# Contracting the second-layer bias over 2 rows instead of 128 in a one-core MoE and attention kernel

## The chip, the core and the metric

One core of a Trainium2 chip. Its engines run side by side and are tied by semaphores: TensorE (PE, with its weight loads PEld), VectorE (DVE), ScalarE (ACT), GpSimd (POOL) and SyncE (SP, which here only issues DMAs). The metric is the device time of one execution in microseconds (us), the median of several.

## The reference

x is [4, 512, 128]. One layer adds half of a mixture-of-experts block, then windowed attention, then half of the mixture block again:

```python
def ffn(x):                                   # x normalised, 2048 tokens of 128
    combine = top-2 softmax weights of x_flat @ gate_w.T      # 8 experts
    h = gelu(einsum('th,ehf->tef', x_flat, W1) + b1)          # 128 -> 512
    y = einsum('tef,efh->teh', h, W2) + b2                    # 512 -> 128
    out = einsum('teh,te->th', y, combine)
    sh = gelu(x_flat @ sW1 + sb1)
    return out + sh @ sW2 + sb2
x = x + 0.5 * ffn(layernorm(x))
x = x + attention(layernorm(x))               # 8 heads, 2 kv heads, window 32
x = x + 0.5 * ffn(layernorm(x))
```

The parts that matter here are the terms `+ b2` and `+ sb2`.

## The kernel before

Tokens go in four phases of 1024 (halves of the batch, first mixture block then second). In each phase the router sorts the tokens by expert into 23 tiles of 128 slots, and each tile is a *routed unit*: GpSimd gathers its 128 rows from DRAM with an indirect DMA (`gather`, L502, tile xg), TensorE turns them (L685), ScalarE moves them to xgt (L939), SyncE copies the expert's first weights to w_tile (L434), TensorE makes z with 12 matmuls (L588 to L590, each number split in a high and a low fp16 part), ScalarE applies gelu into h (L882), TensorE makes y with four fp32 matmuls, each of which the trace shows as two (L624), and adds the bias (L627), ScalarE copies y to ysb (L895), and GpSimd scatters it back to DRAM (`give_back`, L510, yd). A phase also has 8 *shared units* for the shared expert, 4 for each block of 512 tokens: L659 to L661 make z, L639 makes y, and the last of the four adds the bias (L644), after which VectorE adds the result to x (L1117).

There are 92 routed units and 32 shared ones, so 92 bias matmuls of 128 columns (L627) and 8 of 512 (L644). The bias comes in through TensorE: the stationary operand is `ones16`, [128, 128] of ones, and the moving one is `wb2`, whose partition 0 holds the high and partition 1 the low fp16 part of all biases. Partitions 2 to 127 are zero: GpSimd clears the whole tile at the start (L540), and SyncE waits for that before the DMA that fills rows 0 and 1 (L397, L398). All matmuls of the two layers contract over 128 rows.

The order of each engine is written out by hand: unit n's first product stands in step n, its second product in step n + 2, and tables of numbers put everything else between them (turning rows, router, attention). GpSimd in step n gives back unit n - 3 and gathers unit n + 8. The router of a phase ends in `positions` (L706, L709) and `tell_slots` (L720) on TensorE, with VectorE between and behind them (L1155 to L1198); its last result, the row numbers, is what the first gather of the phase waits for. Attention has matmuls of other shapes: `scores` adds a mask with two matmuls over 128 rows and 512 columns (L774), and then runs matmuls over 64 rows (64*128 in the trace, L659 to L661 on stage and k_hi). `turn_weights` turns three matrices with fp32 transposes, of which one (L730) has 32 rows.

```python
pe.matmul(to, ones16[:, :], wb2[:, bass.ds(e, 1), :]...)      # L627, behind the four of L624
pool.memset(wb2[:, :, :], 0.0).then_inc(b_cleared, 1)          # L540
```

Of the kernel before, what the change touches and what calls it, by code (L numbers as in the profile page):

```python
# [10 lines left out]
F16 = mybir.dt.float16  # L11
# [3 lines left out]
P = 128  # L15
# [160 lines left out]
def macaron_kernel(nc, x_in, sink_in, wq_in, bq_in, wk_in, bk_in, wv_in, bv_in, wo_in, bo_in,  # L176
                   gate_in, w1_in, b1_in, w2_in, b2_in, sw1_in, sb1_in, sw2_in, sb2_in, out):
    NBLK, BT, D = x_in.shape
    E, _, F = w1_in.shape
    NE = E + 1  # L180
    SHARED = E
    TT = BT // P
# [16 lines left out]
    with ExitStack() as ctx:  # L199
        def sb(name, shape, dt=F32):  # L200
            return ctx.enter_context(nc.sbuf_tensor(name, shape, dt))

        def sem(name):
            return ctx.enter_context(nc.semaphore(name))
# [5 lines left out]
        bd = nc.dram_tensor("bd", (2, NE, D), F16).ap()  # L210
# [16 lines left out]
        w1_tile = sb("w1_tile", [P, WR, WW + FC])  # L227
        sw1 = sb("sw1", [P, 2 * FC, P], F16)
        w2 = sb("w2", [P, NE, FC, D])
        wb2 = sb("wb2", [P, NE, D], F16)  # L230
        b_raw, b_hi, b_lo = sb("b_raw", [NE, D]), sb("b_hi", [NE, D], F16), sb("b_lo", [NE, D], F16)
        b1_raw = sb("b1_raw", [E * FC, P])
        sb1_raw, sb1 = sb("sb1_raw", [FC, P]), sb("sb1", [P, FC])
# [10 lines left out]
        upper16, ones16 = sb("upper16", [P, P], F16), sb("ones16", [P, P], F16)  # L244
# [14 lines left out]
        lane, start = sb("lane", [P, 2 * HT]), sb("start", [P, 2 * HT])  # L259
# [44 lines left out]
        gate_loaded, b_loaded, aw_loaded = sem("gate_loaded"), sem("b_loaded"), sem("aw_loaded")  # L304
        made, dve_made, rows_made = sem("made"), sem("dve_made"), sem("rows_made")
        b_hi_done, b_split, b_stored, b_ready, b1_ready = sem("b_hi_done"), sem("b_split"), sem("b_stored"), sem("b_ready"), sem("b1_ready")
        b_cleared = sem("b_cleared")
        gate_hi_done, gate_ready = sem("gate_hi_done"), sem("gate_ready")
        w_hi_done, w_split, w1_hi_done, w1_split = sem("w_hi_done"), sem("w_split"), sem("w1_hi_done"), sem("w1_split")
        wo_ready, aw_hi_done, aw_ready, masks_made = sem("wo_ready"), sem("aw_hi_done"), sem("aw_ready"), sem("masks_made")  # L310
# [65 lines left out]
        def _(sp):  # L376
# [17 lines left out]
            def load_biases():  # L394

                sp.wait_ge(b_stored, 32)
                sp.wait_ge(b_cleared, 1)  # L397
                sp.dma_start(wb2[0:2, :, :], bd).then_inc(b_ready, 16)  # L398

            def load_attention():  # L400
                sp.dma_start(wq_raw[:, :], wq_in).then_inc(aw_loaded, 16)
# [20 lines left out]
            def copy_weights(r):  # L422

                ph, _, i, _ = UNITS[ROUTED[r]]
                if i == 0:
                    sp.wait_ge(te_ready, ph + 1)
                if r == 0:
                    sp.wait_ge(w1_split, E)
                    sp.wait_ge(b1_ready, 1)
                if r >= WR:  # L430
                    sp.wait_ge(z_ready, ROUTED[r - WR] + 1)
                    sp.wait_ge(gelu_done, ROUTED[r - WR] + 1)
                e = sp.value_load(te[0:1, ph, i:i + 1], min_val=0, max_val=E - 1)
                sp.dma_start(w1_tile[:, r % WR], w1[:, bass.ds(e, 1)].rearrange("p a c -> p (a c)"))\  # L434
                    .then_inc(w1_copied[r % WR], 16)
# [36 lines left out]
            for e in range(E):  # L472
                load_w1(e)
            store_biases()
            load_biases()
            store_rows(0)
            for e in range(E):
# [9 lines left out]
        def _(pool):  # L487
# [49 lines left out]
            pool.iota(id_i[:, 1, :].rearrange("p (k t) -> p k t", t=HT), [[0, 2], [P, HT]], base=0,  # L537
                      channel_multiplier=1).then_inc(rows_made, 1)
            pool.memset(half[:, :], -0.5)
            pool.memset(wb2[:, :, :], 0.0).then_inc(b_cleared, 1)  # L540
            pool.memset(ident[:, :], 0.0).then_inc(made, 1)
            pool.wait_ge(made, 1)
            pool.affine_select(out=ident[:, :], in_=ident[:, :], compare_op=ALU.not_equal, fill=1.0,
# [28 lines left out]
        def _(pe):  # L572
            experts = {}

            def first_routed(u):
                ph, _, i, _ = UNITS[u]
                r = routed_no(ph, i)
                if i == 0:
                    pe.wait_ge(te_ready, ph + 1)
                experts[u] = pe.value_load(te[0:1, ph, i:i + 1], min_val=0, max_val=E - 1)  # L580
                moved(pe, USE[("xtr", ph, i // 2)])
                pe.wait_ge(w1_copied[r % WR], 16 * (r // WR + 1))
                w = w1_tile[:, r % WR, 0:WW].bitcast(F16).rearrange("p (c f) -> p c f", f=P)
                hi, lo = xgt[:, (ph * PAIRS + i // 2) % XT, i % 2, 0, :], xgt[:, (ph * PAIRS + i // 2) % XT, i % 2, 1, :]
                to = z[:, u % 2, :]
                for c in range(FC):
                    part = to[:, c * P:(c + 1) * P]
                    pe.matmul(part, w[:, c, :], hi, start=(c == 0), stop=False, skip_group_check=True)  # L588
                    pe.matmul(part, w[:, c, :], lo, start=False, stop=False, skip_group_check=True)  # L589
                    op = pe.matmul(part, w[:, FC + c, :], hi, start=False, stop=True, skip_group_check=True)  # L590
                op.then_inc(z_ready, 1)
# [20 lines left out]
            def open_result(u):  # L612

                use = Y_USE[u]
                if use >= 2:
                    pe.wait_ge(y_used[use % 2], use // 2)

            def second_routed(u):
                open_result(u)
                e = experts[u]  # L620
                to = y[:, Y_USE[u] % 2, 0:D]
                pe.wait_ge(gelu_done, u + 1)
                for c in range(FC):
                    pe.matmul(to, h32[:, u % HB, c * P:(c + 1) * P],  # L624
                              w2[:, bass.ds(e, 1), c, :].rearrange("p a d -> p (a d)"), start=(c == 0), stop=False,
                              skip_group_check=True)
                pe.matmul(to, ones16[:, :], wb2[:, bass.ds(e, 1), :].rearrange("p a d -> p (a d)"), start=False, stop=True,  # L627
                          skip_group_check=True).then_inc(unit_done, 1)

            def second_shared(u):  # L630
                ph, _, g, c = UNITS[u]
                to = y[:, Y_USE[u] % 2, :]
                if u == 0:
                    pe.wait_ge(w2_loaded[SHARED], 16)
                if c == 0:
                    open_result(u)
                pe.wait_ge(gelu_done, u + 1)
                for t in range(TT):
                    op = pe.matmul(to[:, t * D:(t + 1) * D], h32[:, u % HB, t * P:(t + 1) * P], w2[:, SHARED, c, :],  # L639
                                   start=(c == 0 and t == 0), stop=False, skip_group_check=True)  # L640
                if c == FC - 1:
                    if u == FC - 1:
                        pe.wait_ge(b_ready, 16)
                    op = pe.matmul(to.rearrange("p (t d) -> p t d", d=D), ones16[:, :],  # L644
                                   wb2[:, SHARED, :].unsqueeze(1).broadcast_to([P, TT, D]), start=False, stop=True,
                                   skip_group_check=True)
                op.then_inc(unit_done, 1)

            def second_product(u):
                if u == routed_at(0, 0):  # L650
                    for e in range(E):
                        pe.wait_ge(w2_loaded[e], 16)
                if UNITS[u].routed:
                    second_routed(u)
                else:
                    second_shared(u)
# [825 lines left out]
```

## Time and profile before

| | us |
|---|---|
| median of 3 runs | 362.48 (361.7 to 363.23) |
| the profiled execution | 363.23 |
| its span in the trace | 361.5 |
| PE busy | 294.8 (82%) |
| ACT busy | 236.1 (65%) |
| POOL busy | 203.9 (56%) |
| DVE busy | 174.2 (48%) |
| mean granted TensorE clock, share of full | 0.948 |

A busy PE counts matmuls from their start to their end in PSUM, and they overlap: one takes 219 ns and the next starts some 56 ns behind it. So what a matmul costs is read from the distance between starts, not from its duration. The chain that ended last is followed back from the last instruction, and its pieces are laid end to end.

### The profile page before, as it was taken

How to read it: one execution, taken by the hardware profiler on the slowest of the kernel's cores; microseconds unless marked ns; L12 is line 12 of the kernel's file. 1: busy time of each engine (PE TensorE's matmuls, PEld its weight loads, DVE VectorE, ACT ScalarE, POOL GpSimd, SP SyncE). 2: the span in 40 equal slices, each digit the busy share in tenths (PEclk: the TensorE clock that was granted, in tenths of full speed). 3: DMA queues.
4: the chain of work that ended last, by engine and by line, in shares of the span. 5: the costliest groups of instructions: out<-in, count | busy, mean ns of one | idle time of the engine just before them, and what ended most of it. 6: DMA issues, size and time to landing. Idle time of an engine off the chain costs nothing.

```text
span 361.5 us, 10765 instructions
## 1 busy us (share of the span) xinstructions
PE 294.8 (82%) x3591; PEld 263.6 (73%) x3599; DVE 174.2 (48%) x623; ACT 236.1 (65%) x666; POOL 203.9 (56%) x221
## 2 busy tenths in 40 slices
PE   0693698989858988898992896998999979987990
PEld 0382587979657677898972885888988869976980
DVE  7979504026126488655594528962659730000005
ACT  4980286777427868949851795799495457876640
POOL 6204747777674873608446767762254077777630
PEclk9998599999969999999995899999999999999896
DMA  7791764563463342503318442342221574555114
GB/s 231 250 238 36 251 203 152 176 166 115 165 201 122 104 131 66 160 2 101 116 37 295 131 155 100 114 148 57 76 88 34 175 230 168 200 198 139 54 44 161
DMA packets 39222, 50.51 MB, mean 140 GB/s; under 512 B 5803, under 2 KB 23296, under 8 KB 39170
## 3 DMA queue, kind: packets, MB, share of 16 engines
q1 hardware_dynamic: 33192, 37.73, 30.4%
q0 software_dynamic: 5888, 12.07, 12.8%
q8 instruction: 32, 0.52, 0.6%
q14 instruction: 20, 0.16, 0.1%
q10 hardware_dynamic: 90, 0.03, 0.0%
HBM read 16.32 MB, written 9.18 MB: 71 GB/s over the span
## 4 chain that ended last, share of the span: by engine, by line
PE 35%; DVE 16%; issue 13%; DMA 12%; ACT 12%; POOL 10%; SPq 1%; ACTq 0%; DVEq 0%; POOLq 0%
PE y L624 12%; DMA xg<-xr,from_row 8%; POOL xg L502 5%; POOL yd L510 4%; PE z L588 4%; ACT h L882 3%; PE z L590 3%; PE z L589 3%; PE y L639 3%; PE m L806 2%; ACT xn L919 2%; DVE stage L1257 2%; DVE x L1217 2%; DVE at_lane L1175 2%; PE m L685 1%
## 5 line engine op out<-in xcount | busy, mean ns | idle before, releaser
L882 ACT ACTIVATE h<-z,w_tile 128x128 f32<-128x128 f32 x368 | 105.5, 375 | 37.0 <-PE z L590 35.5
L510 POOL DMA_INDIRECT yd<-ysb,to_row x92 | 92.0, 999 | 59.5 <-ACT ysb L895 41.6
L502 POOL DMA_INDIRECT xg<-xr,from_row x92 | 89.9, 978 | 61.3 <-issue 37.6
L624 PE MATMUL y<-w,h 128*128 x736 | 102.7, 283 | 0.0
L624 PEld LDWEIGHTS y<-w,h 128*128 128x128 f32 x736 | 91.0, 193 | 1.9
L588 PE MATMUL z<-xgt,w_tile 128*128 128x128 f16 x368 | 69.2, 224 | 13.3 <-issue 4.1
L589 PE MATMUL z<-xgt,w_tile 128*128 128x128 f16 x368 | 69.3, 225 | 0.0
L590 PE MATMUL z<-xgt,w_tile 128*128 128x128 f16 x368 | 69.3, 225 | 0.0
L588 PEld LDWEIGHTS z<-xgt,w_tile 128*128 128x128 f16 x368 | 37.0, 100 | 20.3 <-issue 14.6
L939 ACT ACTIVATE xgt<-m 128x512 f16<-128x512 f16 (+1 forms) x48 | 27.6, 589 | 34.2 <-PE m L685 33.7
L1117 DVE SCALAR_TENSOR_TENSOR x<-y,x 128x512 f32<-128x512 f32 x8 | 5.5, 691 | 80.3 <-PE y L644 80.3
L685 PE MATMUL m<-ident,xg 128*128 128x128 f16 x184 | 20.0, 229 | 23.1 <-DMA xg<-xr,from_row 23.1
L639 PEld LDWEIGHTS y<-w,h 128*128 128x128 f32 x256 | 36.5, 213 | 3.0 <-issue 0.3
L639 PE MATMUL y<-w,h 128*128 128x128 f32 x256 | 38.1, 299 | 0.0
L589 PEld LDWEIGHTS z<-xgt,w_tile 128*128 128x128 f16 x368 | 37.0, 100 | 0.5
L590 PEld LDWEIGHTS z<-xgt,w_tile 128*128 128x128 f16 x368 | 37.1, 101 | 0.0
L895 ACT ACTIVATE ysb<-y 128x128 f32<-128x128 f32 x92 | 26.7, 290 | 12.0 <-PE y L627 11.3
L887 ACT ACTIVATE h<-z,sb 128x512 f32<-128x512 f32 x32 | 21.8, 686 | 17.3 <-PE z L661 17.3
L685 PEld LDWEIGHTS m<-ident,xg 128*128 128x128 f16 x184 | 12.7, 102 | 26.8 <-DMA xg<-xr,from_row 14.1
L491 POOL TENSOR_TENSOR rstd<-ve,half 128x4 f32<-128x4 f32 x12 | 13.2, 1100 | 23.1 <-DVE ve L1086 23.0
L1217 DVE SCALAR_TENSOR_TENSOR x<-stage,s_gate,x 128x128 f32<-128x128 f32 x64 | 18.2, 348 | 7.8 <-DMA stage<-yd 7.3
L919 ACT ACTIVATE xn<-x,nmr,rstd 128x128 f32<-128x128 f32 x48 | 19.8, 492 | 3.0 <-POOL rstd L491 1.4
(198 smaller groups left out, 476.9 us busy)
## 6 DMA issues: line engine op xcount, KB each, us to landing
w_tile<-w SPq DMA_DIRECT2D x92, 258.0 KB
stage<-yd SPq DMA_DIRECT2D x8, 512.0 KB, 4.4
stage<-in_L_ffn_W_dram SPq DMA_DIRECT2D x8, 256.0 KB, 5.9
xr<-xs SPq DMA_DIRECT2D x8, 256.0 KB, 2.9
w<-in_L_ffn_W_dram SPq DMA_DIRECT2D x8, 256.0 KB, 4.6
xg<-xr,from_row POOLq DMA_INDIRECT x92
yd<-ysb,to_row POOLq DMA_INDIRECT x92, 2.6
x<-in_L_attn_x_dram SPq DMA_DIRECT2D x4, 256.0 KB, 4.1
```

Of the source, the lines that this page charges most:

```text
L502: pool.indirect_dma_start(out=xg[:, r % XR, :], out_offset=None, in_=xr[ph], in_offset=bass.IndirectOffsetOnAxis(ap=from_row[:, ph, i:i + ...
L510: pool.indirect_dma_start(out=yd[ph], out_offset=bass.IndirectOffsetOnAxis(ap=to_row[:, ph, i:i + 1], axis=0), in_=ysb[:, r % YR, :], in_o ...
L588: pe.matmul(part, w[:, c, :], hi, start=(c == 0), stop=False, skip_group_check=True)
L589: pe.matmul(part, w[:, c, :], lo, start=False, stop=False, skip_group_check=True)
L590: op = pe.matmul(part, w[:, FC + c, :], hi, start=False, stop=True, skip_group_check=True)
L624: pe.matmul(to, h32[:, u % HB, c * P:(c + 1) * P], w2[:, bass.ds(e, 1), c, :].rearrange("p a d -> p (a d)"), start=(c == 0), stop=False, s ...
L639: op = pe.matmul(to[:, t * D:(t + 1) * D], h32[:, u % HB, t * P:(t + 1) * P], w2[:, SHARED, c, :], start=(c == 0 and t == 0), stop=False, ...
L685: op = pe.transpose(bank16(k)[:, at:at + P], xg[:, r % XR, part * D:(part + 1) * D], ident16[:, :])
L882: op = act.activation(h32[:, u % HB, cols], z[:, u % 2, cols], ACT.Gelu, bias=bias[:, c:c + 1], scale=1 / WS)
L895: act.activation(ysb[:, r % YR, :], y[:, Y_USE[u] % 2, 0:D], ACT.Copy).then_inc(y_used[Y_USE[u] % 2], 1)
L919: op = act.activation(xn[:, s, t, :], x[:, T + t, :], ACT.Identity, bias=nmr[:, s, t:t + 1], scale=rstd[:, s, t:t + 1])
L939: act.activation(xgt[:, (ph * PAIRS + q) % XT, 0:n].rearrange("p t k d -> p (t k d)"), bank16(k)[:, 0:2 * n * P], ACT.Copy)\
```

## The change

The tile of biases gets 2 partitions instead of 128, both bias matmuls contract over those 2 rows alone (2 rows of ones against 2 rows of biases), and what cleared the other 126 rows goes, with its semaphore and SyncE's wait. The number and order of the matmuls stay, as do their columns; on GpSimd one instruction is gone.

```diff
-        wb2 = sb("wb2", [P, NE, D], F16)
+        wb2 = sb("wb2", [2, NE, D], F16)
...
-        b_cleared = sem("b_cleared")
...
                 sp.wait_ge(b_stored, 32)
-                sp.wait_ge(b_cleared, 1)
-                sp.dma_start(wb2[0:2, :, :], bd).then_inc(b_ready, 16)
+                sp.dma_start(wb2[:, :, :], bd).then_inc(b_ready, 16)
...
             pool.memset(half[:, :], -0.5)
-            pool.memset(wb2[:, :, :], 0.0).then_inc(b_cleared, 1)
             pool.memset(ident[:, :], 0.0).then_inc(made, 1)
...
-                pe.matmul(to, ones16[:, :], wb2[:, bass.ds(e, 1), :].rearrange("p a d -> p (a d)"), start=False, stop=True,
+                pe.matmul(to, ones16[0:2, :], wb2[:, bass.ds(e, 1), :].rearrange("p a d -> p (a d)"), start=False, stop=True,
                           skip_group_check=True).then_inc(unit_done, 1)
...
-                    op = pe.matmul(to.rearrange("p (t d) -> p t d", d=D), ones16[:, :],
-                                   wb2[:, SHARED, :].unsqueeze(1).broadcast_to([P, TT, D]), start=False, stop=True,
+                    op = pe.matmul(to.rearrange("p (t d) -> p t d", d=D), ones16[0:2, :],
+                                   wb2[:, SHARED, :].unsqueeze(1).broadcast_to([2, TT, D]), start=False, stop=True,
                                    skip_group_check=True)
```

## Rows read from the trace of the kernel before

**Rows 1.** Page, chain that ended last: shares of the span by engine.

```profile
PE 35%; DVE 16%; issue 13%; DMA 12%; ACT 12%; POOL 10%; SPq 1%; ACTq 0%; DVEq 0%; POOLq 0%
```

**Rows 2.** Bias matmuls by line: ns min/median/max, first and last start us, form.

```profile
L627 PE MATMUL y<-wb,ones x92: 219/219/314, 48.1 to 346.9; 128*128 x92
...
L644 PE MATMUL y<-wb,ones x8: 379/379/379, 25.2 to 351.8; 128*128 128x512 f16 x8
```

**Rows 3.** Timeline of PE around a bias matmul: start us, us, what.

```profile
304.25 1.11 PE L624 MATMUL y<-w,h 128*128 x8
305.19 0.22 PE L627 MATMUL y<-wb,ones 128*128 x1
305.25 0.22 PE L588 MATMUL z<-xgt,w_tile 128*128 128x128 f16 x1
```

**Rows 4.** Timeline of PE in `scores`: from 128 rows to 64, and the last over 64.

```profile
141.61 0.38 PE L774 MATMUL m<-win,identb 128*128 128x512 bf16 x1 [0.38 <-DVE stage L1257]
141.92 0.21 PE L659 MATMUL m<-k_hi,stage 64*128 64x64 f16 x2
...
142.60 0.20 PE L661 MATMUL m<-k_hi,stage 64*128 64x64 f16 x2
```

**Rows 5.** Timeline of PEld at the same place.

```profile
142.73 0.11 PEld L774 LDWEIGHTS m<-win,identb 128*128 128x128 bf16 x2
```

**Rows 6.** Timeline of PE in `turn_weights`: 128, 32 and 128 rows.

```profile
94.19 0.27 PE L729 MATMUL m<-ident,wk_raw 128*128 128x128 f32 x1
94.39 0.24 PE L730 MATMUL m<-ident,wv_raw 32*128 32x32 f32 x1
94.57 0.33 PE L732 MATMUL m<-ident,wo_perm 128*128 128x128 f32 x1
```

**Rows 7.** Timeline at the start, all engines.

```profile
1.62 1.05 POOL L540 MEMSET wb<- 128x1152 f16 x1
1.66 1.23 DVE L1330 CAST col<-coli 128x128 f32<-128x128 int32 x1 [0.58 <-POOL id_i L537]
...
7.31 0.87 DVE L1079 BATCH_NORM_STATS2 stats<-x 128x6 f32<-128x128 f32 x4 [0.77 <-DMA x<-in_L_attn_x_dram]
```

**Rows 8.** Chain that ended last, bias matmuls in it: start us, us, what.

```profile
46.20 0.22 PE y L644
...
81.42 0.06 PE y L627
...
93.61 0.06 PE y L627
...
276.55 0.06 PE y L627
...
345.48 0.07 PE y L627
```

**Rows 9.** Timeline of POOL in the last phase.

```profile
319.10 0.97 POOL L502 DMA_INDIRECT xg<-xr,from_row  x1 [0.30 <-PE m L685]
320.37 0.99 POOL L510 DMA_INDIRECT yd<-ysb,to_row  x1 [0.30 <-issue]
...
347.78 0.97 POOL L510 DMA_INDIRECT yd<-ysb,to_row  x1 [0.63 <-ACT ysb L895]
```

**Rows 10.** Timeline of PE, places where it waited.

```profile
188.70 0.70 PE L720 MATMUL m<-told,at_lane 128*128 128x69 f16 x16 [0.37 <-DVE told L1181]
...
321.94 0.28 PE L685 MATMUL m<-ident,xg 128*128 128x128 f16 x2 [1.17 <-DMA xg<-xr,from_row]
...
332.94 0.29 PE L685 MATMUL m<-ident,xg 128*128 128x128 f16 x2 [1.83 <-DMA xg<-xr,from_row]
```

**Rows 11.** Timeline of DVE in the last router.

```profile
283.01 0.69 DVE L1117 SCALAR_TENSOR_TENSOR x<-y,x 128x512 f32<-128x512 f32 x1 [0.78 <-PE y L644]
```

**Rows 12.** Stretches of 5 us: busy us (instructions) of PE, PEld, DVE, ACT, POOL; PE clock, DMA, GB/s.

```profile
75.00:80.00 5.00, 3.73 (x52) 3.17 (x51) 1.08 (x5) 3.08 (x12) 3.91 (x4) 1.00 0.60 182
335.00:340.00 5.00, 5.00 (x48) 4.93 (x47) 0.00 (x0) 2.92 (x12) 3.78 (x5) 0.72 0.18 59
```

## The prediction

> **What bounds the kernel now.** I read the chain that ended last first, because no engine is busy all through: TensorE holds 35% of it, VectorE 16%, DMA and ScalarE 12% each, GpSimd 10% [rows 1]. So the bound changes by stage. The bias matmuls stand in the chain 48 times, 45 of L627 and 3 of L644; the reader sees the first, the ends of the group at 81.42 to 93.61 (8 of them), the last of a group of 9 from 258.63, and the last of all [rows 8]. Each holds 0.06 us there, or 0.22 for the one of 512 columns. That is their price as they are: back-to-back, a bias matmul takes one slot of 0.06 us (305.19 to 305.25, [rows 3]), though its record says 219 ns [rows 2], since its end overlaps its follower.
>
> One part of the chain is not what it seems. From 299.73 to 317.99 it runs over TensorE with 10 of L627 and one of L644, and leaves it for the gather at 319.10, released by L685. But that gather began 0.30 us behind the instruction ahead of it, and so did the scatter at 320.37, which waited for nobody [rows 9]. The 0.30 is GpSimd's own step, so GpSimd and not TensorE sets the pace there: a unit costs it a gather and a scatter, 2 x 1.28 us, against some 1.7 to 1.9 on TensorE. TensorE waits for gathered rows 1.17 us at 321.94 and 1.83 at 332.94 [rows 10]. From 48.9 to about 80 the picture is the same.
>
> **The contraction over 2 rows.** The columns that stream stay (128 or 512), so the slot itself stays at 0.06 or 0.22. What the trace must tell is what it costs to put a matmul of few rows between matmuls of 128. It has two places for that.
>
> First, `scores`. The second mask matmul, 128 rows by 512 columns, starts at 141.61 and the first over 64 rows at 141.92: 0.31 us [rows 4], where a matmul of 512 columns holds 0.22 of the chain [rows 8]. Nothing is waited for. So the way in costs 0.09. On the way out, the last pair over 64 rows starts at 142.60 [rows 4] and the next weights over 128 rows are loaded at 142.73 [rows 5]: 0.13 for a slot of some 0.03, so 0.10.
>
> Second, `turn_weights`. L729 (128 rows) to L730 (32 rows) takes 0.20, L730 to L732 (128 rows) 0.18 [rows 6]. The eight fp32 pieces of L624 take 0.94 us, 0.12 each [rows 3], so the way in costs 0.08; L730 has a quarter of the columns, 0.03, so the way out costs 0.15. The two pairs give 0.19 and 0.23. I take **0.20 us** for a bias matmul that is left again at once, and 0.10 where only its own end is waited for. The ends of the range are nothing (the bias matmul has the full 128 output columns and TensorE might treat it as before) and 0.23.
>
> The Trainium skill says in TensorEngine Tiling (Array Packing), Tiling Modes, Key Properties, that changing the tiling mode drains TensorE, while a change of tile alone does not; this trace agrees so far as the 0.09 and 0.10 go, and the rule speaks against this change.
>
> Edge by edge the price is small, and it is paid 100 times, 20 us of TensorE. What counts is where TensorE has no slack:
>
> - To 48.9: one L644 in the chain at 46.20. **+0.2**.
> - 48.9 to 80.0: GpSimd's pace, which carries the 0.2. TensorE has no gap from 61.1 to 75.8 (8 bias matmuls, +1.6) and one more behind that (+0.2), then 1.27 us of 5 idle in the stretch 75 to 80 [rows 12]. It comes out 0.5 late, against 0.2 for GpSimd: **+0.3** more.
> - 80.0 to 93.7: TensorE back-to-back, 8 in the chain [rows 8]. **+1.6**. The router's last matmuls stand behind the eighth and the next phase's gathers behind them, so nothing takes it back.
> - 93.7 to 133: DMA, then VectorE and ScalarE. One L644, of which VectorE waits for the end (0.1), and some leak through ScalarE's queue (0.2). **+0.3**.
> - 133 to 177.4: 7 in the chain, and one at 175.87 in front of the logits that VectorE waits for. 1.6, less the 0.38 that TensorE waited at 141.61 anyway [rows 4]. **+1.3**.
> - 177.4 to 191: VectorE leads; TensorE has 5 bias matmuls before L720, and 0.37 + 0.26 of slack there: the first is its wait in front of L720 [rows 10], the second from VectorE being busy until it uses the result. **+0.4**.
> - 191 to 250: 5 in the chain; the rest is ScalarE, VectorE and gathers. **+1.0**.
> - 250 to 288: 9 in the chain up to 276.55 [rows 8], the last of them and the L644 at 282.60 ahead of an addition for which VectorE waits 0.78 [rows 11]: 8 x 0.2 and 0.3. **+1.9**.
> - 288 to 332.9: GpSimd's pace. 11 bias matmuls cost 2.2 before 321.94, where 1.17 lie idle; the 5 behind them make it 2.0, against 1.83 [rows 10]. **+0.2**.
> - 332.9 to the last scatter at 347.78, which waits for ysb [rows 9]: 6 full and one end. **+1.3**.
>
> Sum: **+8.5 us**. Against the profiled execution's own 363.23 this is 371.7; that execution lies 0.75 above the median of 362.48, so the median becomes 371.0.
>
> **The clearing that goes.** L540 holds GpSimd 1.05 us at the start, and while it runs, VectorE's first conversion takes 1.23 us [rows 7]; both could be done a microsecond sooner. But at 7.31 VectorE waits 0.77 for a block of x from DRAM [rows 7], and the chain comes in through that DMA, issued at 2.38 by SyncE, whose queue waits for none of this. The DMA hides it: what goes is made idle. **0**, at most the whole 1.05 if that DMA came sooner, for which nothing speaks. SyncE's wait for the clearing had long been met, since the clearing ended at 2.67 and its DMA is issued at 14.40. With it go no other waits.
>
> **The clock.** The granted clock is 0.72 in 335 to 340 [rows 12], after the 1.83 us of idleness at 332.94. If TensorE comes there with no idleness left, the clock may stay full, and up to 1.5 us of the last sum come back; or a new gap elsewhere may cost as much. I take neither and put 1.5 either way into the range.
>
> **The rivals.**
>
> *Fewer rows cost nothing, not slower than before.* The 0.09 and 0.10 could belong to what else differs in those places: weights read from a strided tile in `scores`, 32 output rows in `turn_weights`. A bias matmul keeps 128 output columns and a plain operand. Then the sum is 0 and the time is 362.5, and it decides at a price under 0.02 us a piece. Against it: two unlike places (fp16 and 64 rows, fp32 and 32 rows) show the same size. The Trainium skill states in TensorE: Matmul & The Clock Gate, LDWEIGHTS, that a load of weights over 32 rows takes as long as one over 128. This trace agrees, with about 0.1 us for both in `scores`; by that alone the time would be this rival's.
>
> *Half of it.* Both ways out in my rows have a semaphore wait in front of the next matmul. If that wait is what costs 0.10, and at L627 it is met early, only the way in is left: 8.5 / 2, the time is 366.8.
>
> *More.* If TensorE's 20 us leak further, because the stages that GpSimd and ScalarE lead have less slack than the idle sums say (the buffers couple them in order), or a piece costs 0.23 or more, half of the other 11.5 us comes on top of 8.5: 376.5 at the worst, 374 more likely.
>
> *The start gains and the rows cost nothing.* The full 1.05 of L540: 361.4.
>
> **How the numbers follow.** Main case, 371.0: 0.62. Nothing: 0.13. Half: 0.12. More: 0.10. Gain: 0.03. The main case's own bounds are 1.5 for the clock and 0.23 instead of 0.20 (+1.3) upwards, and 1.5 and about 1 of slack that I have missed downwards: 368.5 to 373.8. The range reaches over the case of the half and most of the one above: 366 to 375. A measurement of this kernel can tell about 0.5%, 1.8 us, from no change. Faster by over that: 0.02. Within: 0.14. Slower: 0.84.
>
> **What would show it.** In the changed kernel's trace: L627's and L644's forms read 2*128; the distance from the last L624 to the bias matmul grows from 0.12 to some 0.2 and from it to the next matmul from 0.06 to some 0.16; a unit in the stretch behind 80 takes 1.87 instead of 1.67; a bias piece in the chain holds 0.15 or more; at 332.94 TensorE waits little; VectorE's wait for x at the start grows to about 1.7. The prediction is wrong if those distances are as before, or if they grew and GpSimd's and ScalarE's stages stretched with them.

## The result, and the profile after

| | before | changed |
|---|---|---|
| median | 362.86 us | 373.32 us |
| lowest and highest | 361.7 to 364.35 | 372.41 to 374.22 |
| span of the profiled execution | 361.5 | 372.1 |
| its mean granted TensorE clock | 0.948 | 0.943 |

The change makes the kernel slower: ratio 1.0276, 95% interval 1.0245 to 1.0308, 10.5 us. Forecast were 8.5 more, in a range that reached to 12.5 more. In some executions of several kernels here, that of before too, the mean granted clock is 0.91 to 0.93 and the time 6 us or more longer; the ratios leave these out, except for one kernel that had no others.

First the bias matmuls themselves, by line, as in [rows 2]; L624 and L641 of the changed kernel are L627 and L644 of before:

```profile
L624 PE MATMUL y<-wb,ones x92: 223/225/283, 49.4 to 357.5; 2*128 x92
...
L641 PE MATMUL y<-wb,ones x8: 385/385/386, 25.7 to 362.6; 2*128 2x512 f16 x8
```

By duration nothing has happened: 225 ns against 219. The distances tell it. Timeline of PE in the changed kernel, back-to-back, the counterpart of [rows 3]:

```profile
85.15 1.11 PE L621 MATMUL y<-w,h 128*128 x8
86.19 0.22 PE L624 MATMUL y<-wb,ones 2*128 x1
86.35 0.23 PE L585 MATMUL z<-xgt,w_tile 128*128 128x128 f16 x1
```

From the first piece of y to the bias matmul it is 1.04 us instead of 0.94, and from there to the next matmul 0.16 instead of 0.06. 0.10 in and 0.10 out, 0.20 for each: the price that was read off `scores` and `turn_weights` [rows 4 to 6]. A unit, laid end to end, in the chain of the changed kernel (start us, us, what):

```profile
87.19 0.95 PE y L621 x8
88.14 0.16 PE y L624
88.30 0.16 PE z L585
...
89.08 0.95 PE y L621 x8
```

87.19 to 89.08 is 1.89 us, where the kernel before needs 1.67 (84.46 to 86.13 in its chain). The bias piece holds 0.16 against 0.06 [rows 8], and so does the first piece of z behind it: one carries the way in, the other the way out.

Where it ends up is read from the first gather of each phase, on which everything behind it hangs. These are GpSimd's rows for phases two, three and four, of before and then of the changed kernel (timeline: start us, us, what, idle time ahead):

```profile
95.59 0.99 POOL L502 DMA_INDIRECT xg<-xr,from_row  x1 [0.31 <-issue]
...
190.96 0.99 POOL L502 DMA_INDIRECT xg<-xr,from_row  x1 [4.09 <-issue]
...
288.37 1.00 POOL L502 DMA_INDIRECT xg<-xr,from_row  x1 [10.15 <-issue]
```

```profile
97.66 0.98 POOL L500 DMA_INDIRECT xg<-xr,from_row  x1 [0.38 <-issue]
...
194.43 0.99 POOL L500 DMA_INDIRECT xg<-xr,from_row  x1 [3.46 <-issue]
...
297.53 1.00 POOL L500 DMA_INDIRECT xg<-xr,from_row  x1 [10.36 <-issue]
```

The stretches between them, in us:

| stretch | before | changed | more | forecast |
|---|---|---|---|---|
| to the second phase's first gather | 95.59 | 97.66 | 2.1 | 2.1 |
| to the third's | 95.37 | 96.77 | 1.4 | 2.0 |
| to the fourth's | 97.41 | 103.10 | 5.7 | 2.9 |
| to the end of the span | 73.13 | 74.57 | 1.4 | 1.5 |

In this one pair of executions three of four stretches came out within 0.6, and the third phase is 2.8 over. Inside it, two jumps are not the work of a few bias matmuls: between the bias matmuls at 220.78 and 228.16 of before the lag grows from 4.0 to 5.6 us, and between those at 268.66 and 274.56 from 6.9 to 8.7. Both lie where the granted clock fell. Stretches of 5 us of the changed kernel (length, busy us and instructions of PE, PEld, DVE, ACT, POOL; PE clock, DMA share, GB/s):

```profile
225.00:230.00 5.00, 2.57 (x52) 1.57 (x52) 2.44 (x9) 2.49 (x5) 2.32 (x3) 0.75 0.23 79
...
275.00:280.00 5.00, 3.99 (x57) 3.59 (x57) 2.87 (x9) 2.71 (x12) 1.93 (x2) 0.87 0.28 83
280.00:285.00 5.00, 5.00 (x37) 3.64 (x36) 2.64 (x12) 2.29 (x7) 1.79 (x2) 0.79 0.05 16
```

The kernel before had 1.00 in the corresponding stretches:

```profile
220.00:225.00 5.00, 2.20 (x60) 1.75 (x60) 3.46 (x7) 2.38 (x5) 3.73 (x4) 1.00 0.26 91
225.00:230.00 5.00, 4.64 (x95) 4.19 (x95) 4.89 (x11) 2.29 (x8) 2.96 (x3) 1.00 0.12 37
```

The first fall comes behind 2.43 us in which TensorE waited for VectorE, but the kernel before waited 2.64 in the same place and kept its clock (timeline of PE, before and then changed):

```profile
223.63 0.38 PE L774 MATMUL m<-win,identb 128*128 128x512 bf16 x1 [2.64 <-DVE v L1268]
```

```profile
227.43 1.03 PE L771 MATMUL m<-win,identb 128*128 128x512 bf16 x2 [2.43 <-DVE v L1265]
```

The jumps are 1.6 us with one bias matmul in it and 1.8 us with two; at 0.2 apiece that leaves 1.4 and 1.4 for the clock. That these are together the missing 2.8 is chance, for the clock also differs at the start of the phase, the other way: it is 0.61, 0.50 and 0.87 in the three slices from 190 to 205 of before, and 0.67, 0.64 and then 1.00 from 195 to 210 of the changed kernel, whose lag falls there from 3.5 us at the gather to 3.2 at the first bias matmul. Added up over the stretch in slices of 5 us, the clock holds back some 5.1 us of full speed before and 6.9 in the changed kernel, 1.8 more.

The last phase shows what GpSimd's pace hides. From 299.57 to 319.77 of before the lag of the bias matmuls grows by 0.2 each, from 9.2 to 11.0 us, and at the next, behind the wait for gathered rows, it is 9.7. That wait was 1.17 us [rows 10] and is gone; the following one is shorter, and GpSimd has gone on in its own step of 0.30. From 311.71 to 337.41 the changed kernel's chain runs over GpSimd. Timeline of PE in the changed kernel, and behind it that of POOL:

```profile
342.28 0.29 PE L682 MATMUL m<-ident,xg 128*128 128x128 f16 x2 [1.24 <-DMA xg<-xr,from_row]
```

```profile
338.71 0.97 POOL L500 DMA_INDIRECT xg<-xr,from_row  x1 [0.30 <-issue]
339.98 0.99 POOL L508 DMA_INDIRECT yd<-ysb,to_row  x1 [0.30 <-issue]
341.28 0.97 POOL L500 DMA_INDIRECT xg<-xr,from_row  x1 [0.30 <-PE m L682]
```

And the start: without the clearing, VectorE's first conversion takes 0.23 us instead of 1.23, and the microsecond is waited away ahead of the DMA of x, 1.08 us at the first block, which starts 0.24 later than before all the same, and 1.23 us instead of 0.77 at the third [rows 7]:

```profile
1.67 0.23 DVE L1327 CAST col<-coli 128x128 f32<-128x128 int32 x1 [0.59 <-POOL id_i L535]
...
3.85 0.87 DVE L1076 BATCH_NORM_STATS2 stats<-x 128x6 f32<-128x128 f32 x4 [1.08 <-DMA x<-in_L_attn_x_dram]
...
8.02 0.87 DVE L1076 BATCH_NORM_STATS2 stats<-x 128x6 f32<-128x128 f32 x4 [1.23 <-DMA x<-in_L_attn_x_dram]
```

The third block starts at 8.02 instead of 7.31 because x came later in this execution. In the profiles of the kernels with the clearing left in place it starts anywhere from 7.13 to 8.64.

### The profile page after: what moved, and what is told of

It reads as the page before. It is cut to its first block, busy times and chain, and to the rows that moved or that the text cites. A ratio compares the mean times of both kernels' runs of the same rounds, so it can differ in the third digit from the quotient of the medians.

```text
span 372.1 us, 10771 instructions
## 1 busy us (share of the span) xinstructions
PE 315.5 (85%) x3599; PEld 268.9 (72%) x3599; DVE 173.6 (47%) x623; ACT 239.9 (64%) x666; POOL 202.2 (54%) x220
## 4 chain that ended last, share of the span: by engine, by line
PE 42%; POOL 16%; DVE 14%; issue 12%; DMA 9%; ACT 6%; SPq 1%; DVEq 0%; POOLq 0%; ACTq 0%
PE y L621 12%; POOL xg L500 9%; POOL yd L508 6%; DMA xg<-xr,from_row 5%; PE z L585 4%; PE m L803 3%; PE z L587 3%; PE z L586 3%; PE y L636 3%; DVE stage L1254 2%; PE y L624 2%; PE m L791 2%; ACT h L879 2%; DVE x L1214 2%; DMA x<-in_L_attn_x_dram 2%
## 5 line engine op out<-in xcount | busy, mean ns | idle before, releaser
L682 PEld LDWEIGHTS m<-ident,xg 128*128 128x128 f16 x184 | 11.7, 100 | 22.7 <-issue 12.7
```

The source lines that it names most:

```text
L682: op = pe.transpose(bank16(k)[:, at:at + P], xg[:, r % XR, part * D:(part + 1) * D], ident16[:, :])
```

## The experiments

Each was timed against the kernel before on the same chip. The chips of these runs gave the kernel before medians of 363.6 to 364.8 and wider spreads than the first, so ratios are compared and not times.

**Matmuls cut, clearing kept.**

```diff
-                pe.matmul(to, ones16[:, :], wb2[:, bass.ds(e, 1), :]...
+                pe.matmul(to, ones16[0:2, :], wb2[0:2, bass.ds(e, 1), :]...
```

(and the same in the shared one).

> The kernel before with the two bias matmuls cut to 2 rows and nothing else: the tile keeps its 128 partitions, the clearing and SyncE's wait stay. Theory (the matmuls carry the whole change): +10 us over before, 372.5 to 374, and the distance from the bias matmul to the next is 0.16 us. Rival (the missing clearing carries part of it, by moving the start): at least 1 us away from that, under 372 or over 375.

Ratio 1.0359 (1.027 to 1.0448). The median, 375.17, lies a hair over the 375 where the rival begins, but this chip's kernel before is slower too (364.19), and the interval takes in the whole change's 1.0276. The timeline shows 0.16 us from the bias matmul to the next (89.03 to 89.19). The matmuls alone carry a loss of the full size. Whether the missing clearing gives a microsecond back cannot be read from this interval; the run with the clearing moved asks that.

**64 rows and 96 rows.** The same edit with `[0:64]` and `[0:96]`.

> As rows2_cleared, but the bias matmuls contract over 64 rows (62 of them zero). Theory (what costs is that a matmul uses a part of the array's rows between matmuls that use all): the same price, 0.16 us to the next matmul and +9 to +11 us. Rival (the price belongs to very few rows, or to a load of 2 rows): about half of it or nothing, under +6 us.

> As rows2_cleared, but over 96 rows. Theory (the rows that a matmul uses are grouped as whole, half or quarter array, as the Trainium skill's page TensorEngine Tiling (Array Packing), Tiling Modes, lists them, and 96 rows fit only the whole): the time of before, within 1 us, 0.06 us to the next matmul. Rival (any number of rows under 128 changes the mode, or the price falls evenly with the rows): +2.5 to +10 us.

64 rows: 1.0330 (1.0261 to 1.0399). 96 rows: 1.0013 (0.998 to 1.0046). Timeline of PE, 64 rows and then 96:

```profile
90.16 0.23 PE L627 MATMUL y<-wb,ones 64*128 x1
90.32 0.23 PE L588 MATMUL z<-xgt,w_tile 128*128 128x128 f16 x1
```

```profile
89.99 0.22 PE L627 MATMUL y<-wb,ones 96*128 x1
90.05 0.22 PE L588 MATMUL z<-xgt,w_tile 128*128 128x128 f16 x1
```

0.16 us at 64 rows as at 2, 0.06 at 96 as at 128. The price is a step, not a slope: it is the same for 2 and 64 rows between neighbours of 128 and nothing for 96. Where between 64 and 96 the step lies was not run. The Trainium skill gives a drain of TensorE at a change of mode in TensorEngine Tiling (Array Packing), Tiling Modes; its list of modes (128, 64 or 32 rows) fits both runs, 96 rows counting as 128.

What the 0.10 consists of can be read from the rows of the weight loads (PEld). Before, the ones for a bias matmul are loaded 0.11 us ahead of it, while earlier matmuls still run. In the changed kernel a load and its matmul stand at the same time, on the way in and on the way out. These are the loads for the bias matmul and for the matmul behind it, before (their matmuls start at 86.92 and 86.97) and changed (86.19 and 86.35, above):

```profile
86.81 0.10 PEld L627 LDWEIGHTS y<-wb,ones 128*128 128x128 f16 x1
86.92 0.10 PEld L588 LDWEIGHTS z<-xgt,w_tile 128*128 128x128 f16 x1
```

```profile
86.19 0.09 PEld L624 LDWEIGHTS y<-wb,ones 2*128 2x128 f16 x1
86.35 0.10 PEld L585 LDWEIGHTS z<-xgt,w_tile 128*128 128x128 f16 x1
```

With 96 rows the load is 0.11 ahead again (89.88 for 89.99). The load takes as long as it did, but it has stopped running beside the matmuls ahead of it, and its 0.09 to 0.10 us is the size of the edge. `scores` showed this too, with the load at 141.91 for the matmul at 141.92 [rows 4]. Whether TensorE has to run empty first, or only the load is held back, these records do not tell apart.

**The clearing moved, not dropped.** 128 rows; the memset of wb2 behind GpSimd's other clearings.

```diff
-            pool.memset(wb2[:, :, :], 0.0).then_inc(b_cleared, 1)
             pool.memset(ident[:, :], 0.0).then_inc(made, 1)
...
             pool.memset(tri[:, :, :], 128.0).then_inc(made, 1)
+            pool.memset(wb2[:, :, :], 0.0).then_inc(b_cleared, 1)
```

> The kernel before, bias matmuls over 128 rows, with GpSimd's clearing of the bias tile moved behind its other clearings at the start. VectorE's first conversions should fall from 1.2 us to 0.2. Theory (the DMA of x hides it): the time of before within 1 us. Rival (the start gains, and the change is the sum of that gain and a larger loss): 1 us faster than before.

1.0041 (1.0011 to 1.0072): no gain, if anything 1.5 us more. The conversion falls to 0.24 us as in the changed kernel, and the wait for x takes it up (timeline at the start):

```profile
1.66 0.24 DVE L1330 CAST col<-coli 128x128 f32<-128x128 int32 x1 [0.59 <-POOL id_i L537]
...
8.14 0.87 DVE L1079 BATCH_NORM_STATS2 stats<-x 128x6 f32<-128x128 f32 x4 [1.31 <-DMA x<-in_L_attn_x_dram]
```

**Two 2-row matmuls in a row.** The changed kernel with L624 written twice, so that the routed bias is added twice.

```diff
+                pe.matmul(to, ones16[0:2, :], wb2[:, bass.ds(e, 1), :]..., start=False, stop=False, ...)
                 pe.matmul(to, ones16[0:2, :], wb2[:, bass.ds(e, 1), :]..., start=False, stop=True, ...)
```

> The changed kernel with the routed bias matmul over 2 rows written twice in a row, so that the routed bias is added twice. Theory (what costs is the way into and out of the 2-row matmul, not the matmul): the second one costs a slot of 0.06 us, 92 times 5.5 us of TensorE of which half shows: +2 to +3.5 us over the changed kernel, 375.5 to 377. Rival (each 2-row matmul costs 0.2 us more): +8 us or more, over 381.

1.0275 (1.0233 to 1.0317), the changed kernel's own ratio. In the timeline the second starts 0.07 behind the first, its weights loaded 0.06 ahead of it, and the way out stands once:

```profile
90.13 0.23 PE L624 MATMUL y<-wb,ones 2*128 x1
90.20 0.21 PE L626 MATMUL y<-wb,ones 2*128 x1
90.35 0.23 PE L585 MATMUL z<-xgt,w_tile 128*128 128x128 f16 x1
```

So 2-row matmuls are as cheap as others among themselves; the switch costs. The extra 2 to 3.5 us that I expected from the slots did not show: the intervals of the two ratios are 2.3 us wide or more, and the profiled execution had a mean granted clock of 0.952 against 0.943.

**The bias matmul first.** In both kernels, the routed bias matmul opens the sum, ahead of TensorE's wait for gelu.

```diff
                 to = y[:, Y_USE[u] % 2, 0:D]
+                pe.matmul(to, ones16[...], wb2[...], start=True, stop=False, skip_group_check=True)
                 pe.wait_ge(gelu_done, u + 1)
                 for c in range(FC):
-                    pe.matmul(..., start=(c == 0), stop=False, ...)
+                    op = pe.matmul(..., start=False, stop=(c == FC - 1), ...)
-                pe.matmul(to, ones16[...], wb2[...], start=False, stop=True, ...).then_inc(unit_done, 1)
+                op.then_inc(unit_done, 1)
```

> The changed kernel (2 rows) with the routed bias matmul in that place. Theory (0.10 us each for the way in and out, paid wherever it stands if TensorE has no slack): in the back-to-back stretch near 85 us a unit still takes 1.87 us; where TensorE waits for gelu both ways lie in the wait, so 0 to 3 us faster than the changed kernel, still 7 us or more over before. Rival (the price is that the 2-row matmul has to wait for the sum of the four fp32 matmuls ahead of it in the same bank): the way in goes, a unit takes 1.77 us, and about half of the loss is back, +5 us over before.

> The kernel before, 128 rows, with the routed bias matmul written ahead of TensorE's wait for gelu and of the four matmuls of y, so that it opens the sum. Theory: where TensorE has no slack the same slot of 0.06 us is paid, where it waits for ScalarE the slot goes into the wait: 0 to 1 us faster than before, not to be told from it. Rival (closing the sum with the bias costs more than its slot): over 2 us faster.

2 rows: 1.0245 (1.0187 to 1.0303), 128 rows: 0.9991 (0.9938 to 1.0044). With 2 rows in the back-to-back stretch (timeline of PE):

```profile
86.95 0.22 PE L587 MATMUL z<-xgt,w_tile 128*128 128x128 f16 x1
87.10 0.22 PE L619 MATMUL y<-wb,ones 2*128 x1
87.25 1.16 PE L623 MATMUL y<-w,h 128*128 x8
...
89.01 0.23 PE L619 MATMUL y<-wb,ones 2*128 x1
```

A unit takes 1.91 us (87.10 to 89.01), the way in and the way out are 0.15 each against the slot of 0.06, and the ratio is that of the changed kernel. So the 0.10 in is not a wait for the sums of the fp32 matmuls, which now stand behind the bias matmul. The program has a wait at either place here, for the buffer of y and for gelu, but the trace shows no idle time at them. That the wait for gelu would hide some of it is neither shown nor ruled out by this interval. With 128 rows the place makes no difference that can be measured, by three executions alone (360.8 to 365.5 us): in the other eight of 11 the mean granted clock was 0.922 to 0.930 and the time 368.9 to 372.9.

**One phase at a time.** 2 rows in the routed bias matmuls of one phase, 128 in all others, the clearing kept.

```diff
+                k2 = 2 if UNITS[u].ph in (2,) else P
-                pe.matmul(to, ones16[:, :], wb2[:, bass.ds(e, 1), :]...
+                pe.matmul(to, ones16[0:k2, :], wb2[0:k2, bass.ds(e, 1), :]...
```

> The kernel before with 2 rows in the 23 routed bias matmuls of the second phase alone. Theory (stage sums, 8 of 23 on the path and some more leaking): +1.4 to +2.0 us. Rival (all 23 are paid, 23 x 0.21): +4.8 us.

> The kernel before with 2 rows in the 23 routed bias matmuls of the third phase alone. My stage sums give that phase (191 to 280 us) +2.5; comparing the traces of before and after gives about +5 (of which 1.5 lies where the clock fell). Theory A (ScalarE's and VectorE's lead hides part): +2 to +3. Theory B (nearly every bias matmul of that phase is paid, 23 x 0.21 = 4.8): +4 to +5.

> The kernel before with 2 rows in the 23 routed bias matmuls of the last phase alone. Theory (GpSimd sets the pace until the last rows are gathered, then 6 to 7 are paid): +1.3 to +1.6 us, 18 or more of the first 16 hidden. Rival (the chain's reading, where TensorE also leads from 300 to 318): +3.4 us or more, 16 or more times 0.21.

| phase cut | ratio | in us | forecast for its stretch |
|---|---|---|---|
| second | 1.0065 (1.0039 to 1.009) | +2.4 | 2.0 |
| third | 1.0184 (1.0107 to 1.0261) | +6.7 | 2.9 |
| fourth | 1.0022 (0.9987 to 1.0057) | +0.8 | 1.5 |

The intervals of the second and fourth phase take in the sums, and both rivals fall: not all of the 23 are paid, and in the fourth the chain's reading of TensorE from 300 to 318 is wrong, since 16 of them there would have cost 3.4 us. In the third phase the interval, 3.9 to 9.5 us from three executions, lies above the forecast and theory A, and takes in theory B. Its profiled execution is at the low end, 4.6 above that of before, and the stretch from the third phase's first gather to the fourth's holds all of it: 102.82 us (190.16 to 292.98) against 97.41, 5.4 more. Part of that is clock. Stretches of 5 us, as above:

```profile
225.00:230.00 5.00, 4.53 (x130) 3.93 (x131) 4.03 (x8) 2.73 (x9) 1.98 (x2) 1.00 0.13 38
...
270.00:275.00 5.00, 3.98 (x61) 3.59 (x59) 2.90 (x8) 2.62 (x11) 1.93 (x2) 0.90 0.31 95
275.00:280.00 5.00, 5.00 (x35) 3.80 (x35) 2.68 (x11) 2.48 (x8) 1.24 (x2) 0.76 0.04 13
```

The clock falls at the same work as in the changed kernel's second fall, around the router's matmuls; the first fall isn't there. 0.10 and 0.24 of full speed for 5 us each are at most 1.7 us, which leaves 3.7 or more. The kernel with 64 rows lost no clock in either place:

```profile
225.00:230.00 5.00, 2.92 (x40) 1.97 (x41) 4.05 (x6) 2.77 (x8) 4.44 (x4) 1.00 0.32 111
...
275.00:280.00 5.00, 3.98 (x62) 3.59 (x62) 2.86 (x9) 2.96 (x13) 1.93 (x2) 1.00 0.31 95
280.00:285.00 5.00, 5.00 (x41) 3.65 (x40) 4.02 (x17) 2.84 (x9) 2.02 (x3) 1.00 0.09 30
```

Its stretch is 101.29 us, 3.9 more than before, where I had summed 2.9. But before is one execution too, and among kernels that have 128 rows in this phase it is the fastest. The table has the same stretch, from the third phase's first gather to the fourth's, in the profiles of the kernels with the routed bias in the sum, with its mean granted clock. It leaves out 96 rows and the bias first over 128 rows, whose profiled executions had a mean clock of 0.926 and 0.922.

| rows in this phase | kernels | us | clock |
|---|---|---|---|
| 128 | before; second phase cut; fourth phase cut; clearing moved | 97.41; 98.27; 97.98; 98.31 | 0.95 |
| 64 or 2 | 64 rows; bias first | 101.29; 101.80 | 0.95 |
| 2 | changed; clearing kept; twice; third phase cut | 103.10; 102.74; 102.69; 102.82 | 0.93 |

At like clock the few rows cost 3.0 to 4.4 us here, and with them the lower clock comes to another 0.9 to 1.8. That the bias matmuls are not all of what sets the third cut's stretch apart from that of before can be seen inside it too: 1.0 of its 5.4 us lies between the gather and the first bias matmul (12.48 us against 11.47), which has 128 rows there, and the kernel with the second phase cut, all 128 rows in the third, takes 12.26.

The three cuts together with the forecast 2.1 for the first phase, which wasn't run alone, would be 12.0 us, against 10.5 for the whole; the third one's interval is wide enough for that.

**The routed bias matmul left out.** 128 rows elsewhere, the clearing kept; the routed bias is missing from the sum.

```diff
-                    pe.matmul(..., start=(c == 0), stop=False, ...)
+                    op = pe.matmul(..., start=(c == 0), stop=(c == FC - 1), ...)
-                pe.matmul(to, ones16[:, :], wb2[:, bass.ds(e, 1), :]..., start=False, stop=True, ...).then_inc(unit_done, 1)
+                op.then_inc(unit_done, 1)
```

> The kernel before without its routed bias matmul (the routed bias b2 is left out; the shared one stays). Theory (it costs a slot of 0.06 us, and some 40 of 92 lie where TensorE has no slack): 2 to 3 us faster than before, 359.8 to 360.8. Rival (the matmul's recorded 0.22 us is its cost): 8 us faster or more.

> The kernel no_bias once more (the routed bias is left out), since its first profile and three of its four times lay where TensorE's clock had fallen. Theory (a slot of 0.06 us each, 40 of 92 on the path): 2 to 3 us faster than before. Rival (the recorded 0.22 us): 8 us or more faster.

The first run gave four times, 361.85, 370.11, 370.49 and 371.85, and no ratio. The second gave five from 367.8 to 371.78 and 1.015 (1.0092 to 1.0209). Both theories miss: 92 matmuls less, and these executions are slower. What they say of the slot is there nevertheless (timeline of PE in the second run):

```profile
86.03 0.22 PE L588 MATMUL z<-xgt,w_tile 128*128 128x128 f16 x1
...
87.65 0.22 PE L588 MATMUL z<-xgt,w_tile 128*128 128x128 f16 x1
```

A unit takes 1.62 us, against 1.67: the slot of a full-height bias matmul is 0.05, and the third phase's first gather starts at 189.87, 1.1 us ahead of before. The fourth's starts at 293.38, 5.0 behind. Between them the clock fell to its lower level (stretches as above):

```profile
245.00:250.00 5.00, 3.33 (x38) 3.12 (x36) 0.00 (x0) 4.97 (x13) 0.99 (x1) 1.00 0.14 31
250.00:255.00 5.00, 5.00 (x32) 5.00 (x31) 1.36 (x5) 3.27 (x11) 0.98 (x1) 0.63 0.42 154
255.00:260.00 5.00, 5.00 (x25) 5.00 (x25) 3.18 (x14) 0.00 (x0) 0.00 (x0) 0.50 0.04 13
260.00:265.00 5.00, 5.00 (x32) 4.94 (x33) 1.70 (x9) 1.00 (x3) 2.06 (x2) 0.50 0.00 0
```

where before has 1.00 from 240 to 270. TensorE had waited 1.67 us for ScalarE right ahead of it, at 248.69; before it waits 1.15 there. 0.37, 0.50 and 0.50 of full speed for 5 us each are 6.9 us, about what turns a lead of 1.1 into a lag of 5.0. In both runs the executions of 367.8 us and more had a mean granted clock of 0.913 to 0.927; the one of 361.85 had 0.944, and it lies 2.9 below its comparison's median of 364.78. So the ratio 1.015 sets executions at this lower clock against those of before at 0.947 and more. Timed beside the second run, the kernel before took 370.15, 370.27 and 370.33 us at a mean clock of 0.925 and 0.926; without the bias matmul it took 367.80 and 367.87 at 0.926, 2.4 less. In the first run this does not repeat (370.11 at 0.927 against 369.63 and 370.55 at 0.926). The 2 to 3 us that were expected agree with the second run and with the one execution at 0.944, and are not shown beyond that.

What differs is how often the clock is lost: in 8 of 9 executions without the routed bias matmul, in 8 of 11 with it in front at 128 rows, and in 10 of 53 of the kernel before.

## Why the prediction was right or wrong, point by point

**The price of an edge: right.** 0.20 for both edges was chosen between the 0.19 of `scores` and the 0.23 of `turn_weights`, which do other work in another layout, and L624 shows 0.10 in and 0.10 out. The 0.15 read for the way out of `turn_weights` is not found again. The rival "fewer rows cost nothing", with its argument from the load of weights, falls: the load is as long as it was (0.09 us, 0.10 before), but at an edge it is no longer hidden. "Half of it", the wait at the way out, falls too: the program waits ahead of the next unit's first matmul in both kernels, the trace shows no idle time there, and before passes the same place in 0.06.

**The sum by stages: close in three, short in the third phase.** A comparison of two executions gives 2.1, 1.4, 5.7 and 1.4 for forecasts of 2.1, 2.0, 2.9 and 1.5. The close ones are in part luck, for each stretch differs by up to 1.5 us between kernels that have 128 rows in it. The same profiles as in the table above, kernels with 128 rows in the stretch against those with 2 or 64 rows in all phases, in us:

| stretch | 128 rows, median (range) | few rows, median (range) | more | forecast |
|---|---|---|---|---|
| to the second phase's first gather | 96.1 (95.6 to 97.1), 5 kernels | 98.1 (97.7 to 99.9), 5 | 2.0 | 2.1 |
| to the third's | 94.6 (94.3 to 95.4), 4 | 97.0 (96.7 to 97.1), 5 | 2.4 | 2.0 |
| to the fourth's | 98.1 (97.4 to 98.3), 4 | 102.7 (101.3 to 103.1), 5 | 4.6 | 2.9 |
| to the end of the span | 73.2 (73.1 to 73.9), 4 | 74.6 (73.1 to 75.4), 5 | 1.4 | 1.5 |

The step that failed is **"The clock"**: "I take neither and put 1.5 either way". It looked at one place, behind 332.94, and not at stretches where before has 1.00 and the change could lose it. There the changed kernel lost some 0.9 to 1.8 us of the third phase. At the place it did look at, both of its cases came: the changed kernel's clock falls as before (0.85 and 0.81 from 340 to 350, against 0.94 and 0.72 from 330 to 340), while with 64 rows and with the bias matmul twice it stays at 1.00, and their last stretch is 73.1 and 73.4 us, that of before. At like clock the few rows cost 3.0 to 4.4 us of that phase, against the 1.0 and 1.9 that were summed: these two terms are on the small side, by 0.1 to 1.5 us, and the spread of single executions hides by how much.

**What hides it: right.** GpSimd's own pace behind each gather covers the 16 bias matmuls of the last phase up to 332.9: cut alone, that phase costs 0.8 us and not 3.4. The sign that went with it, that TensorE would wait little at 332.94, missed: it waits 1.24 us there of the former 1.83. Of the five bias matmuls behind the first wait the last lags hardly more than the first, 9.8 us against 9.7: idle times of 0.21 and 0.19 us that before has between them, at 323.57 and 325.60, took up part of the price.

**The clearing: right.** 0. Moved or dropped, VectorE is done with its conversions a microsecond sooner and waits for x. The wait at the third block grew to 1.23 us and not to about 1.7, as part of the microsecond is waited away at the first.

**"More": close, for another reason.** The time, 373.3, lies between the main case and it. Its mechanism would have shown in the second and fourth phase too, where the runs give +2.4 and +0.8. Its worst case should read 376.75, half of 11.5 on top of 371.0; nothing hangs on it.

**Open** is why the clock falls more often with the change. Each profile is one execution, and the falls come and go between close kin. The second one, at the router of the third phase, is in the profiles of the changed kernel and of the one with the third phase alone cut, but not in those with 2 rows and the clearing kept, with the matmul twice, or with 64 rows. The first, behind `scores`, is absent with 64 rows, and it also comes with 128 rows in that phase: 0.81 and 0.85 from 220 to 230 in the kernel whose clearing is late, 0.99 and 0.67 in the one with only the fourth phase cut, whose ratios are 1.0041 and 1.0022. Both kernels, like the changed one, got the clock back sooner at the start of the phase (a mean of 0.72 over its first 12 us, before 0.57), so that over the whole stretch they lost no more of it than before did. What is left is the second fall, and its size can be read from the times. Of 26 executions of the changed kernel, 10 had a mean granted clock of 0.947 to 0.952 and took 371.5 to 372.7 us, median 371.8; 16 had 0.940 to 0.944 and took 372.5 to 374.5, median 373.5. So the lower clock goes with some 1.6 us, and at the higher one, which before's profile had too (0.948), the change costs 9.0 us over the 362.86 of before, where 8.5 were summed. Of the 53 executions of before in the experiments, on other chips, 39 had 0.947 or more, 4 had 0.939 to 0.945, and 10 the 0.927 or less spoken of above. The fall to 0.94 is thus common with the change and rare without. No run held the clock fixed, and none shows what in the change brings the fall about.

## What to carry to other kernels

In this kernel a matmul pays for its columns (0.06 us for 128, 0.22 for 512); rows of zeros up to the full height cost nothing, and cutting them to half the height or less between full-height neighbours costs 0.10 us at each edge, the length of a weight load that no longer runs ahead. Pad the contraction, or put the small matmuls behind one another, so that a run of them pays the two edges once. To price an edge before it exists, read the distance between starts where the kernel already changes height, not the durations, and then count only edges in stages where the engine has no slack. Before calling a stage's difference a cost, look at how much that stage differs between executions and kernels without the change: here up to 1.5 us.

## What was not expected

Taking work off TensorE, or only moving it, can change how often the granted clock falls: with 92 matmuls left out, 8 of 9 executions had a mean of 0.927 or less and took 367.8 us or more, against 10 of 53 of the kernel before, and in the profile shown some 14 us of the third phase are at the lower level. Why is not shown. In this kernel up to 2% of a difference can be clock alone (1.6 and 6.9 us above), and a sum over slots cannot see it.

VectorE's first conversion takes 1.23 us while GpSimd's memset runs and 0.23 when it doesn't, one fifth, for the same 128x128 elements. It ends at 2.89, 0.22 us behind the memset's end at 2.67, as if it had begun only then. The microsecond is waited away.
